# Cross-attention in pairs of units, keys split over four units, output turned back and summed by 0/1 products in one bank

**Profile.** How to read it: one execution, slowest core, us unless ns; L and a number is a source line. 1 busy time by engine, 2 the same in 40 slices (tenths; PEclk the granted TensorE clock), 3 DMA queues, 4 the chain that set the end, 5 groups by cost and what they waited for, 6 DMA issues and landing times. The chain is left out here.

```text
span 1947.4 us, 47224 instructions
## 1 busy us (share of the span) xinstructions
PE 1834.6 (94%) x16960; PEld 1185.0 (61%) x16960; DVE 1257.3 (65%) x2123; ACT 837.1 (43%) x1888; POOL 670.6 (34%) x670
## 2 busy tenths in 40 slices
PE   3899999999999999998799999999999999989998
PEld 3667776677766677676355555656565656454553
DVE  7555555555555555554457777777777775479874
ACT  5565666556665666555323323232323233241111
POOL 4676667676776766663100000000000000000000
PEclk9899999999999999999899999999999999999999
DMA  4333334344434334331321222211111110020000
GB/s 146 97 113 102 97 113 118 113 121 116 117 113 116 99 96 118 113 104 43 112 88 57 61 59 66 59 58 54 49 50 46 54 39 27 1 76 6 11 11 17
DMA packets 119341, 148.79 MB, mean 76 GB/s; under 512 B 49088, under 2 KB 81472, under 8 KB 119296
## 3 DMA queue, kind: packets, MB, share of 16 engines
q1 hardware_dynamic: 113152, 115.45, 21.0%
q0 software_dynamic: 6144, 32.79, 5.0%
HBM read 106.50 MB, written 35.40 MB: 73 GB/s over the span
## 5 line engine op out<-in xcount | busy, mean ns | idle before, releaser
L1440 DVE CUSTOM_DVE_ANT_0 shift<-scores,maskrow 128x1601 f32<-128x1601 f32 x256 | 467.7, 1827 | 307.6 <-PE scores L1342 307.6
L1481 ACT ACTIVATE probsT<-tring 128x512 f32<-128x512 f32 (+1 forms) x896 | 451.3, 573 | 348.0 <-PE tring L1355 348.0
L1258 POOL TENSOR_SCALAR shift<-shift,negmax 128x1601 f32<-128x1601 f32 x256 | 411.0, 1607 | 266.4 <-DVE negmax L1440 263.8
L505 PE MATMUL rope_ps<-xT,wslot 128*128 128x512 f32 x1024 | 468.3, 600 | 4.1 <-DMA wslot<-in_wq_rope 4.1
L1355 PE MATMUL tring<-ident,shift 128*128 128x128 f32 x3072 | 393.9, 278 | 0.0
L1355 PEld LDWEIGHTS tring<-ident,shift 128*128 128x128 f32 x3072 | 329.6, 141 | 35.6 <-ACT probsT L1481 0.3
L505 PEld LDWEIGHTS rope_ps<-xT,wslot 128*128 128x128 f32 x1024 | 185.2, 191 | 203.8 <-issue 203.8
L486 POOL COPY vpair<-vnat 64x32 f32 (+1 forms) x256 | 53.0, 207 | 670.2 <-PE out_ps L541 616.9
L1377 PE MATMUL opsum<-probsT,vslot 128*17 128x256 f32 x3072 | 190.7, 381 | 40.3 <-ACT outslot L1493 39.3
L1342 PE MATMUL scores<-kslot,qslot 96*128 96x512 bf16 (+1 forms) x1024 | 216.8, 334 | 7.0 <-DVE negmax L1440 4.6
L685 ACT ACTIVATE aprobs<-aprobs 128x512 f32<-128x512 f32 x128 | 80.6, 630 | 258.4 <-DVE aprobs L615 258.4
(11 more groups left out here) (152 smaller groups left out, 1957.4 us busy)
## 6 DMA issues: line engine op xcount, KB each, us to landing
kparts_scratch<-kpart POOLq DMA_DIRECT2D x48, 400.2 KB, 5.0
kslot<-kparts_scratch SPq DMA_DIRECT2D x128, 150.1 KB
wslot<-in_wq_rope SPq DMA_DIRECT2D x64, 256.0 KB, 2.6
vslot<-in_ctx_v SPq DMA_DIRECT2D x128, 110.5 KB, 5.3
kfull<-in_ctx_kT POOLq DMA_DIRECT2D x16, 800.5 KB, 8.8
kslot<-kparts_scratch SPq DMA_DIRECT2D x128, 100.1 KB
wdeq_scratch<-wdone SPq DMA_DIRECT2D x28, 256.0 KB, 2.1
wslots<-wdeq_scratch SPq DMA_DIRECT2D x28, 256.0 KB, 3.0
```

The lines of the kernel that those rows point to most:

```text
L505: last = nc.tensor.matmul(rope_ps[half][:], wslot[s][:, ch, :], xT[:, ch, half * 512:(half + 1) * 512], start=(ch == 0), stop=(ch == DC - 1))
L1258: g.tensor_scalar(shift[j][:, 0:CTX_LEN], shift[j][:, 0:CTX_LEN], -1.0, negmax[:, j:j + 1], ALU.mult, ALU.add).then_inc(moved, 1)
L1440: v.tensor_tensor_reduce(out=shift[j][:, 0:CTX_LEN], in0=sc_flat[:, 0:CTX_LEN], in1=maskrow[:], scale=-1.0, scalar=3.0e38, op0=ALU.add, op ...
L1481: a.activation(dst, src, ACT.Exp).then_inc(exped, 1)
```

**Starting point.**

| | before |
|---|---|
| time, median of 3 (us) | 1950.25 (1950.03 to 1951.65) |
| the profiled execution (us), and its span | 1949.11, 1947.4 |
| PE busy, of the span | 1834.6 us, 94% |
| DVE, ACT, POOL busy | 65%, 43%, 34% |
| cross-attention units in the span | about 51 to 924 us |
| mean granted TensorE clock | 0.989 |

**Reference program.**

```python
def xattn(q, k, v, mask):                 # q: layernorm(x) 16x64x512, k = v = ctx 16x1601x128
    xq = q.reshape(b, s, 8, 4, 16)        # 8 key/value heads, 4 query heads each, 16 wide
    xk = k.reshape(b, t, 8, 16)
    xv = v.reshape(b, t, 8, 16)
    scores = einsum("bsgrd,btgd->bgrst", xq, xk) / sqrt(16) + mask
    return einsum("bgrst,btgd->bsgrd", softmax(scores), xv).reshape(b, s, 512)

x = x + xattn(layernorm(x), ctx, ctx, mask)
x = x + latent_attention(layernorm(x))    # not touched by the change
x = x + fp8_ffn(layernorm(x))             # not touched by the change
```

**Modification.** Units are taken in pairs. The transposes of a pair are spread over two steps (five chunks of the even unit in the odd step; its last two and all of the odd unit in the even step), and the 65-key chunk comes fourth instead of last, so that it needs both halves shifted. Both `pv` of a pair run one after the other at the end of the odd step into the two halves of `opsum`; one `take` copies the whole bank, one `back` writes over the same bank, and VectorE inverts and normalises all four parts between its two `add_max`. ScalarE no longer normalises. `probsT` and the output slots have three buffers, `outT` has one. The two subtractions of the key split are cut in halves, still in the same units, and each key part is stored as soon as it is made.

```diff
+K_PARTS = 6
+K_HALF = CTX_LEN // 2
+TAIL = FULL_CHUNKS
...
         def split(pool, carrier, b, part):
 
             g = nc.gpsimd
+            half = slice(0, K_HALF) if part % 3 == 1 else slice(K_HALF, CTX_LEN)
             if part == 0:
                 wait_count(pool, k_stored, 48 * b)
                 pool.wait_ge(k_in, 16 * b + 16)
                 carry_wait(pool, carrier)
                 g.tensor_copy(kpart[0][:], kfull[:]).then_inc(k_split, 1)
-            elif part == 1:
-                pool.wait_ge(k_split, 4 * b + 1)
-                g.tensor_tensor(kfull[:], kfull[:], kpart[0][:], ALU.subtract).then_inc(k_split, 1)
-            elif part == 2:
-                pool.wait_ge(k_split, 4 * b + 2)
+            elif part == 3:
+                pool.wait_ge(k_split, K_PARTS * b + 3)
                 carry_wait(pool, carrier)
                 g.tensor_copy(kpart[1][:], kfull[:]).then_inc(k_split, 1)
+            elif part < 3:
+                pool.wait_ge(k_split, K_PARTS * b + 1)
+                g.tensor_tensor(kfull[:, half], kfull[:, half], kpart[0][:, half], ALU.subtract).then_inc(k_split, 1)
             else:
-                pool.wait_ge(k_split, 4 * b + 3)
-                g.tensor_tensor(kpart[2][:], kfull[:], kpart[1][:], ALU.subtract).then_inc(k_split, 1)
-
-        def store_parts(pool, b):
-            pool.wait_ge(k_split, 4 * b + 4)
-            for q in range(3):
-                pool.dma_start(kparts[bass.ds(b, 1), q].rearrange("o p t -> (o p) t"),
-                               kpart[q][:]).then_inc(k_stored, 16)
+                pool.wait_ge(k_split, K_PARTS * b + 4)
+                g.tensor_tensor(kpart[2][:, half], kfull[:, half], kpart[1][:, half],
+                                ALU.subtract).then_inc(k_split, 1)
+
+        def store_part(pool, b, q):
+            pool.wait_ge(k_split, K_PARTS * b + (1, 4, 6)[q])
+            pool.dma_start(kparts[bass.ds(b, 1), q].rearrange("o p t -> (o p) t"), kpart[q][:]).then_inc(k_stored, 16)
...
-                sp.wait_ge(pv_done, i - 1)
+                sp.wait_ge(pv_done, i - i % 2)
...
-        probsT = [sb(f"probsT{i}", [P, NT, 2 * P]) for i in range(2)]
+        probsT = [sb(f"probsT{i}", [P, NT, 2 * P]) for i in range(3)]
         negmax = sb("negmax", [P, 4])
-        outT = [sb(f"outT{i}", [OUT_ROWS, 2 * P]) for i in range(2)]
+        outT = sb("outT", [OUT_ROWS, 4 * P])
         fold = sb("fold", [P, HD + 1])
-        rinv = sb("rinv", [P, 2])
-        outslot = [sb(f"outslot{i}", [P, 2, HD]) for i in range(2)]
+        rinv = sb("rinv", [P, 4])
+        outslot = [sb(f"outslot{i}", [P, 4, HD]) for i in range(3)]
         xa_slot = sb("xa_slot", [P, DM])
...
-                    if parts and u < 4:
-                        split(pool, carrier, b + 1, u)
-                    if parts and u == 3:
-                        store_parts(pool, b + 1)
+                    for part in ((0,), (1, 2), (3,), (4, 5))[u] if parts and u < 4 else ():
+                        split(pool, carrier, b + 1, part)
+                        if part in (0, 3, 5):
+                            store_part(pool, b + 1, part // 2)
...
-            def store(i, s):
-
-                sp.wait_ge(o_done, 2 * i + 2)
-                sp.dma_start(xattn[bass.ds(i, 1)].rearrange("o p c -> (o p) c"),
-                             outslot[s][:].rearrange("p a d -> p (a d)")).then_inc(stored[s], 16)
+            def store(pair):
+
+                sp.wait_ge(o_done, pair + 1)
+                sp.dma_start(xattn[2 * pair:2 * pair + 2].rearrange("a p c -> p a c"),
+                             outslot[pair % 3][:].rearrange("p (a h) d -> p a (h d)", a=2)).then_inc(stored[pair % 3], 16)
...
+                if i % 2 == 0 and i >= 6:
+                    load_v(sp, i - 4, 0, False)
+                    load_v(sp, i - 3, 1, False)
                 load(sp, b, g, i % SLOTS, False, (k_stored, 48 * b + 48))
-                if i >= 4:
-                    load_v(sp, i - 2, i % 2, False)
-                if i >= 5:
-                    store(i - 5, (i - 5) % 2)
-                if b % 2 == 0 and b > 0 and g == 6:
+                if i % 2 == 0 and i >= 8:
+                    store((i - 8) // 2)
+                if b % 2 == 1 and b > 1 and g == 0:
...
-            def turn(i, k, h, chunks=range(FULL_CHUNKS)):
-
-                j = (2 * k + h) % 4
-                pe.wait_ge(moved, 2 * i + h + 1)
-                for ch in chunks:
-                    chunk = h * FULL_CHUNKS + ch
+            def turn(i, k, chunks):
+
+                for chunk in chunks:
+                    if chunk == 0:
+                        pe.wait_ge(moved, 2 * i + 1)
+                    elif chunk == TAIL:
+                        pe.wait_ge(moved, 2 * i + 2)
                     wait_count(pe, exped, CHUNKS * i + chunk - RING + 1)
-                    for q in range(4):
-                        at = (4 * ch + q) * P
-                        last = nc.tensor.transpose(tring[:, ring_at(k + 1, chunk), q * P:(q + 1) * P],
-                                                   shift[j][:, at:at + P], ident[:])
+                    if chunk == TAIL:
+                        at = (NT - 1) * P
+                        for h in range(2):
+                            last = nc.tensor.transpose(tring[0:LAST_T, ring_at(k + 1, chunk), h * P:(h + 1) * P],
+                                                       shift[(2 * k + h) % 4][:, at:at + LAST_T], ident[:])
+                    else:
+                        h, ch = divmod(chunk, FULL_CHUNKS + 1)
+                        for q in range(4):
+                            at = (4 * ch + q) * P
+                            last = nc.tensor.transpose(tring[:, ring_at(k + 1, chunk), q * P:(q + 1) * P],
+                                                       shift[(2 * k + h) % 4][:, at:at + P], ident[:])
                     last.then_inc(t_ready, 1)
 
-            def turn_last(i, k):
-
-                chunk = CHUNKS - 1
-                pe.wait_ge(exped, CHUNKS * i + chunk - RING + 1)
-                at = (NT - 1) * P
-                for h in range(2):
-                    last = nc.tensor.transpose(tring[0:LAST_T, ring_at(k + 1, chunk), h * P:(h + 1) * P],
-                                               shift[(2 * k + h) % 4][:, at:at + LAST_T], ident[:])
-                last.then_inc(t_ready, 1)
-
-            def pv(i, k):
+            def pv(i, k, pair):
 
                 s = k % 2
                 pe.wait_ge(v_loaded[s], 8 * (i - s) + 16)
-                wait_count(pe, o_done, 2 * i)
+                if s == 0:
+                    wait_count(pe, o_done, pair)
                 pe.wait_ge(exped, CHUNKS * i + CHUNKS)
+                pt, lo = probsT[k % 3], 2 * P * s
                 for tile in range(NT - 1):
                     at = 32 * (tile % COL_TILES)
-                    nc.tensor.matmul(opsum[at:at + HD + 1, 0:2 * P], vslot[s][:, tile, :], probsT[s][:, tile, :],
+                    nc.tensor.matmul(opsum[at:at + HD + 1, lo:lo + 2 * P], vslot[s][:, tile, :], pt[:, tile, :],
                                      start=(tile < COL_TILES), stop=False)
                 for part in range(COL_TILES):
                     at = 32 * part
                     cols = slice(part * LAST_COLS, (part + 1) * LAST_COLS)
-                    last = nc.tensor.matmul(opsum[at:at + HD + 1, cols], vslot[s][0:LAST_T, NT - 1, :],
-                                            probsT[s][0:LAST_T, NT - 1, cols], start=False, stop=True)
+                    last = nc.tensor.matmul(opsum[at:at + HD + 1, lo + part * LAST_COLS:lo + (part + 1) * LAST_COLS],
+                                            vslot[s][0:LAST_T, NT - 1, :], pt[0:LAST_T, NT - 1, cols],
+                                            start=False, stop=True)
                 last.then_inc(pv_done, 1)
 
-            def back(i, k):
-
-                pe.wait_ge(outT_ready, i + 1)
-                for h in range(2):
-                    at = out_at(h)
-                    last = nc.tensor.matmul(opsum[:, at:at + HD + 1], outT[k % 2][:, h * P:(h + 1) * P], fold[:],
+            def back(pair):
+
+                pe.wait_ge(outT_ready, pair + 1)
+                for h in range(4):
+                    last = nc.tensor.matmul(opsum[:, h * P:h * P + HD + 1], outT[:, h * P:(h + 1) * P], fold[:],
                                             start=True, stop=True)
                 last.then_inc(back_ready, 1)
 
-            def step(i, k, loads, score=True, trans=True, out=True):
-
-                if score:
+            def step(i, k, loads, pair, first=0, last=NI):
+
+                def known(unit):
+                    return first <= unit < last
+
+                if known(k):
                     qk(i, k, 0, loads)
-                if out:
-                    pv(i - 2, k - 2)
-                if trans:
-                    turn(i - 1, k - 1, 0, (0, 1))
-                if score:
```

(195 more changed lines are left out.)

**Estimate beforehand.** TensorE was taken to bound the units at 6.74 us each. From 1950 us, 61 us of waiting went and 26 us came back (some 20 us GpSimd, a few us starts and drain): 1915 us, between 1888 and 1942 us.

**Effect.** New time over old: 0.9819, so faster.

The changed kernel takes 1915.71 us, the median of 4 runs (1912.67 to 1917.68), against 1950.82 us before in the same comparison: a ratio of 0.9819, with a 95% interval of 0.9807 to 0.9831. It is 35.1 us faster.

The account below looks back on a forecast made before the run.

Parts of the forecast that it names:

- The matmuls stay the same and only their waits can shrink: TensorE, taken as the bound at 6.74 us a unit: matmuls keep number and shape, so only waiting can go.
- VectorE has room for the normalisation between its passes: VectorE, between two passes of a pair: it idles 214.0 us in 179 passes, 1.2 us each, enough to normalise.
- Waiting of 0.48 us a unit goes, 61 us in 128 units: TensorE ahead of the value products: 1.16 us instead of 0.68 us from score product start; the 0.48 us difference should go.
- GpSimd's shifts come late behind the key subtractions and cost 20 us: GpSimd, second and fourth unit of a batch: subtractions between shifts cause 1 to 1.5 us TensorE waiting per batch.
- Start and drain cost a few us: Start and end of the run: later starts and the drain cost a few us, within the 26 us added.
- late shifts in every step: GpSimd: late shifts stall every step by 0.55 us a unit, 70 us, giving 1959 us; chance of slower 0.10.

**Why the prediction was right, and where two of its terms were off.**

The main cause of the 35 us is the one predicted: TensorE no longer waits for the normalisation before it multiplies by the values. Ahead of those products it stood 27.8 us in 600 us before and not at all after. VectorE's normalisation alone, in the unpaired kernel, brought the time from 1950.6 to 1921.3 us, 29.3 us of the 35; ScalarE's last exponential came no earlier there, 0.54 us behind the score product against 0.52 us, so its lighter load is not the cause. Lengthening the wait by 0.3 us a unit, by moving only the product that turns the output back (`back`) to an earlier place, cost 35 us; putting a wait of 2.67 us into each pair of the changed kernel, by normalising behind VectorE's second pass, cost 260 us.

Point by point:

- The matmuls stay the same and only their waits can shrink. Right: 16960 matmuls before and after, a unit of 6.74 us against 6.37 us.
- VectorE has room for the normalisation between its passes. Right: inversion and normalisation took 0.18 and 0.23 us there and were done half a microsecond before the value products.
- Waiting of 0.48 us a unit goes, 61 us in 128 units. The mechanism is right, the term is too large: 0.37 us a unit, some 47 us. The pair gives 0.2 us back where five chunks in a row meet the ring of three banks, and TensorE waits for an exponential.
- GpSimd's shifts come late behind the key subtractions and cost 20 us. This term is too large as well. Of the two subtractions only the second made a step late, by 0.64 us once in a batch, about 8.5 us over the run. With that subtraction nearly left out the time fell by 7.2 us. The prediction costed the subtraction and not the stores behind it. With the old split, whose three stores come together, the same change took 1939.5 us, and two thirds of the gain were lost, about half of that (some 12 us, an estimate from the lengths of the steps) to a lower clock behind the longer stop.
- Start and drain cost a few us. They took about 2.8 us, of 6 allowed.

So 1915 us was met closely by luck, because terms that were too large stood against each other: -47 + 9 + 3 us happened, -61 + 20 + 6 us was written. The way to a slower kernel that was named, late shifts in every step, did not come about; the shifts were late in one step of eight.

What the prediction left out is that the wait had two releasers. In the kernel before, the inversion and ScalarE's last exponential ended within 0.1 us of each other, and ScalarE normalised behind both. So bringing only the inversion forward could not help, and moving the turning product to do so pushed the last exponential from 0.52 to 0.91 us behind the score product. The same happened where VectorE normalised as well: with both edits the unpaired kernel took 1929.9 us, 8.5 us more than with VectorE's normalisation alone, and its value products waited for their own unit's exponentials, again 0.91 us behind the score product. In the pair the value products come a step behind their exponentials. Its step is shorter still, 6.37 us against 6.48 us with VectorE's normalisation alone; what makes this last difference was not tested by itself.

Why the value products of the kernel before wait for the normalisation at all, though they write the half of the bank that it does not read, is a matter of PSUM. The Trainium skill, "PSUM — Partial Sum Buffer", section "PSUM bank collisions raise a hardware error", has it that two engines must not touch one bank on the same partitions at the same time, even at different columns. No run here tries it; all of these kernels keep the engines apart in that bank by waits.

**What to carry to other kernels.**

Before a wait is attacked, list all that its releaser itself had to wait for, program order of its engine included: here the profile named ScalarE, and the cure was another engine with a gap at the right moment, not an earlier input. When a change moves work close behind its producer, the slack of every helper in between shrinks, so cost whatever else sits in that helper's queue, stores as well. Two estimates that cancel are no sign that either is right; check each against the trace.

**What the runs showed of the hardware.**

A wait on TensorE cost more than its length where the clock fell behind it. After a stop of 0.46 us once in a batch, in the changed kernel, and with one of 0.62 us in every unit, in the unpaired kernel with the turning product moved, the granted clock stayed at 1.00, that is 2.4 GHz. After one of 1.44 us, in the changed kernel with the old key split, it was 0.59 over the next stretch, and twelve transposes took 2.20 us, not 1.50; in about every third batch the same stop left it at 1.00, and they took 1.53 us. After 2.67 us in every pair, with the normalisation behind the second pass, it fell to 0.50, and a pair grew by 4.33 us: 1.66 us of it came on top of the wait. The Trainium skill, "TensorE: Matmul & The Clock Gate", section "HAM oscillation — how this bites in real kernels", describes a loop whose wait throttles the clock anew in each turn; the trace of the kernel with the 2.67 us wait agrees, with 0.50 behind every wait and 1.00 in between.

On GpSimd, the halves of a 128x1601 subtraction took 1.72 us each, together more than the whole at 3.25 us.
